# The static order of five engines written anew in a fused attention and expert kernel

## What was changed

Only the order of calls in the lists of GpSimd, ScalarE, VectorE and TensorE changes, and the number, size and place of the filler products, two of which now stand behind an explicit wait for a maximum. No function, tile or bank changes.

```diff
@@ gpsimd
             exponent()
+            zeros()
             rsqrt('P', 0)
+            load_cast(w1, 'w1', w1_cast)
             rsqrt('P', 1)
             values(0)
+            load_cast(w3, 'w3', w3_cast)
+            values(1)
+            rsqrt('M', 0)
             load_cast(w2, 'w2', w2_cast)
-            values(1)
-            load_cast(w1, 'w1', w1_cast)
-            load_cast(w3, 'w3', w3_cast)
-            rsqrt('M', 0)
-            zeros()
             rms_k(0)
+            rsqrt('M', 1)
             rms_k(1)
-            rsqrt('M', 1)
             rsqrt('Q', 0)
-            last_weights()
+            add_o_bias(0)
             query_weights()
             rms_q(0)
-            add_o_bias(0)
-            add_o_bias(1)
             rsqrt('Q', 1)
             rms_q(1)
+            add_f_bias(0)
             rsqrt('F', 0)
+            add_o_bias(1)
+            last_weights()
+            add_f_bias(1)
             rsqrt('F', 1)
-            add_f_bias(0)
-            add_f_bias(1)
...
@@ scalar
             turned(x2nT, x2nT_out, x2nT_kept, 0)
+            keep_norm(0)
+            exp_gate(0)
             squares(k_tok, square_k, ssq_k, k_taken, k_ssq, 0)
-            exp_gate(0)
-            squares(k_tok, square_k, ssq_k, k_taken, k_ssq, 1)
-            keep_norm(0)
             raw_first(1)
             tanh_experts(0, 0)
+            tanh_shared(0)
+            squares(k_tok, square_k, ssq_k, k_taken, k_ssq, 1)
             tanh_experts(0, 1)
-            tanh_shared(0)
             turned(x2nT, x2nT_out, x2nT_kept, 1)
+            exp_gate(1)
             keep_hidden(0, 0)
+            keep_hidden(0, 1)
             keep_norm(1)
...
             turned(x3nT, x3nT_out, x3nT_kept, 1)
+            max1_rows(0, 0)
             squares(q_tok, square_q, ssq_q, q_taken, q_ssq, 1)
-            max1_rows(0, 0)
             exp_second(0, 0)
...
@@ vector
             ln_apply('P', 0)
             ln_moments('P', loaded[1], 16, 1)
-            ln_apply('P', 1)
             max_first(0, 0, 0)
             max_first(0, 0, 1)
             max_first(0, 0, 2)
+            ln_apply('P', 1)
             max_first(0, 0, 3)
...
             k_bias(0)
+            gate(0)
+            diagonal(rrms_k, diag_k, k_rrms, k_diag, 0)
+            divide_first(1)
             k_bias(1)
-            gate(0)
-            divide_first(1)
-            diagonal(rrms_k, diag_k, k_rrms, k_diag, 0)
-            diagonal(rrms_k, diag_k, k_rrms, k_diag, 1)
             add_first(1)
...
             hidden(1, 0)
             q_bias(0)
+            silu(1, 1)
+            q1_weigh(0)
             hidden(1, 1)
+            diagonal(rrms_q, diag_q, q_rrms, q_diag, 0)
             shared_hidden(1)
-            diagonal(rrms_q, diag_q, q_rrms, q_diag, 0)
-            q1_weigh(0)
+            pair_second_queries(0)
             add_experts(1)
-            pair_second_queries(0)
             ln_moments('Q', x2_done, nth(x2_done, 1), 1)
             ln_center('Q', 1)
             max_second(0, 0)
             max_second(0, 1)
             max_second(0, 2)
+            max1_split(0, 0)
             q_bias(1)
-            max1_split(0, 0)
+            max_second(0, 3)
+            max1_split(0, 1)
             q1_weigh(1)
-            max_second(0, 3)
             diagonal(rrms_q, diag_q, q_rrms, q_diag, 1)
-            max1_split(0, 1)
             pair_second_queries(1)
...
@@ tensor
             score_pair(1, 0, 1)
+            busy_for_scores(1, 0, 2)
+            pe.wait_ge(max0, nth(max0, 0, 4))
+            keep_busy(1, sc[3])
             busy_again(0, 0, 0)
+            score_pair(1, 0, 2)
             again_scores(0, 0, 1)
-            score_pair(1, 0, 2)
             again_scores(0, 0, 0)
             score_pair(1, 0, 3)
             turn_max_first(0)
+            pe.wait_ge(max0, nth(max0, 0, 7))
+            keep_busy(1, up[0])
             busy_again(0, 0, 2)
+            again_max(0, 0, 0)
+            again_max(0, 0, 1)
             again_scores(0, 0, 2)
             again_scores(0, 0, 3)
-            again_max(0, 0, 0)
-            again_max(0, 0, 1)
...
             again_max(1, 0, 0)
+            turn_raw_first(0)
             again_max(1, 0, 1)
             again_max(1, 0, 2)
-            turn_raw_first(0)
-            keep_busy(1, gen[1], 256)
+            again_max(1, 0, 3)
+            turn_back_first(0)
+            again_scores(1, 1, 3)
             again_scores(1, 1, 1)
+            again_scores(1, 1, 2)
             again_scores(1, 1, 0)
-            again_scores(1, 1, 2)
-            again_scores(1, 1, 3)
-            turn_back_first(0)
-            again_max(1, 0, 3)
             again_max(1, 1, 0)
             again_max(1, 1, 1)
             again_max(1, 1, 2)
-            keep_busy(1, gen[1], 256)
             again_max(1, 1, 3)
             keys(0)
-            keys(1)
             turn_norm('M', 0, x2nT_out)
             apply_first(1, 0)
             gate(0)
             apply_first(1, 1)
-            keep_busy(1, up[0])
+            keys(1)
+            turn_raw_first(1)
             routed_up(0, 0)
-            turn_raw_first(1)
+            turn_back_first(1)
+            shared(0)
+            keep_busy(2, sc[0], 256)
+            routed_up(0, 1)
             values(0)
-            turn_back_first(1)
-            routed_up(0, 1)
-            values(1)
-            shared(0)
-            turn_hidden(0, 0)
             turn_norm('M', 1, x2nT_out)
             gate(1)
-            routed_up(1, 0)
+            values(1)
+            turn_hidden(0, 0)
             turn_hidden(0, 1)
             expert_down(0)
+            routed_up(1, 0)
             routed_up(1, 1)
-            turn_scaled(k_tok, diag_k, k_diag, kT_out, 0)
-            shared(1)
             turn_norm('Q', 0, x3nT_out)
             queries(0)
+            turn_scaled(k_tok, diag_k, k_diag, kT_out, 0)
             turn_scaled(k_tok, diag_k, k_diag, kT_out, 1)
             turn_hidden(1, 0)
+            shared(1)
             turn_hidden(1, 1)
+            turn_queries(0)
             expert_down(1)
-            turn_queries(0)
             score_second(0)
...
             again_max_second(0, 0)
-            keep_busy(1, sc[3])
+            again_second(0, 1)
+            turn_max_second(0, 1)
             turn_queries(1)
-            turn_max_second(0, 1)
-            again_second(0, 1)
+            keep_busy(1, sc[2], 256)
             again_max_second(0, 1)
...
             again_max_second(1, 1)
+            keep_busy(2, up[0])
             output(0)
             apply_second(1)
-            keep_busy(1, up[0])
-            keep_busy(1, up[0], 256)
+            keep_busy(2, up[0])
             turn_norm('F', 0, x4nT_out)
```

More of the change, by code:

```diff
@@ L473, in _ @@
             pair_queries(0, 0)
+            pair_queries(0, 1)
             turned(ctxT, ctxT_out, ctxT_kept, 0, ctx_banks)
-            pair_queries(0, 1)
+            early_copy()
+            turned(ctxT, ctxT_out, ctxT_kept, 1, ctx_banks)
+            pair_keys(1, 0)
+            pair_keys(1, 1)
             pair_queries(1, 0)
-            pair_keys(1, 0)
-            turned(ctxT, ctxT_out, ctxT_kept, 1, ctx_banks)
-            pair_keys(1, 1)
+            pair_queries(1, 1)
             max0_rows(0)
-            pair_queries(1, 1)
             exp_first(0, 0, 0)
@@ L490, in _ @@
             max0_rows(1)
-            early_copy()
             exp_first(1, 0, 0)
@@ L500, in _ @@
             turned(x2nT, x2nT_out, x2nT_kept, 0)
+            keep_norm(0)
+            exp_gate(0)
             squares(k_tok, square_k, ssq_k, k_taken, k_ssq, 0)
-            exp_gate(0)
-            squares(k_tok, square_k, ssq_k, k_taken, k_ssq, 1)
-            keep_norm(0)
             raw_first(1)
             tanh_experts(0, 0)
+            tanh_shared(0)
+            squares(k_tok, square_k, ssq_k, k_taken, k_ssq, 1)
             tanh_experts(0, 1)
-            tanh_shared(0)
             turned(x2nT, x2nT_out, x2nT_kept, 1)
+            exp_gate(1)
             keep_hidden(0, 0)
+            keep_hidden(0, 1)
             keep_norm(1)
-            exp_gate(1)
-            keep_hidden(0, 1)
             tanh_experts(1, 0)
+            turned(x3nT, x3nT_out, x3nT_kept, 0)
             tanh_experts(1, 1)
+            squares(q_tok, square_q, ssq_q, q_taken, q_ssq, 0)
             keep_keys(0)
-            turned(x3nT, x3nT_out, x3nT_kept, 0)
+            tanh_shared(1)
             keep_keys(1)
-            squares(q_tok, square_q, ssq_q, q_taken, q_ssq, 0)
-            tanh_shared(1)
             keep_hidden(1, 0)
@@ L772, in _ @@
             k_bias(0)
+            gate(0)
+            diagonal(rrms_k, diag_k, k_rrms, k_diag, 0)
+            divide_first(1)
             k_bias(1)
-            gate(0)
-            divide_first(1)
-            diagonal(rrms_k, diag_k, k_rrms, k_diag, 0)
-            diagonal(rrms_k, diag_k, k_rrms, k_diag, 1)
             add_first(1)
+            ln_moments('M', x1_done, nth(x1_done, 1), 1)
```

(41 more changed lines are left out.)

## The program it belongs to

```python
x = x + L0_xattn(layernorm(x), ctx, ctx)      # 8 heads of 16 rows, softmax over 256 columns
x = x + L0_ffn(layernorm(x))                  # 8 routed experts, top 2 by sigmoid + bias, 1 shared
x = x + L1_xattn(layernorm(x), ctx, ...)      # 16 heads; q = rms_norm(linear(x)), k_img, v_img, o
x = x + linear(layernorm(x), weight * scale_weight[:, None]) + bias
# x, ctx: (16, 128, 256) float32; of L1's keys only the 128 context rows (the image part) exist
...
def attention(q, k, v):
    scores = jnp.einsum('bqhd,bkhd->bhqk', q, k) * scale
    probs = jax.nn.softmax(scores, axis=-1)
    return jnp.einsum('bhqk,bkhd->bqhd', probs, v)
...
    h = jax.nn.silu(xb @ w1e.T) * (xb @ w3e.T)
    oe = (h @ w2e.T).astype(routed.dtype)
    out_r = out_r + jnp.where((expert_ids == e)[:, None], oe, 0.0)
```

## The kernel as it stood

| quantity | value |
|---|---|
| time, median of 3 runs | 80.73 us (79.73 to 82.16) |
| profiled execution's own time | 80.04 us |
| its span (slowest core; all cores 77.7 to 78.3) | 78.3 us |
| TensorE busy | 63.5 us, 81% of the span |
| VectorE busy | 52.3 us, 67% |
| ScalarE busy | 34.0 us, 43% |
| GpSimd busy | 17.5 us, 22% |
| chain that ended last, by share | issue 35%, PE 32%, DVE 13%, POOL 8%, ACT 8% |

### One profiled run, no edit

How to read it: one execution, slowest core, us unless ns; L and a number is a source line. 1 busy time by engine, 2 the same in 40 slices (tenths; PEclk the granted TensorE clock), 3 DMA queues, 4 the chain that set the end, 5 groups by cost and what they waited for, 6 DMA issues and landing times.

```text
span 78.3 us, 1561 instructions; the slowest of 8 cores (77.7 to 78.3 us)
## 1 busy us (share of the span) xinstructions
PE 63.5 (81%) x573; PEld 38.5 (49%) x579; DVE 52.3 (67%) x148; ACT 34.0 (43%) x89; POOL 17.5 (22%) x44
## 2 busy tenths in 40 slices
PE   3996799789999999999799894778698999919340
PEld 2352222535434555658465673666386855707120
DVE  5344799998033561699997999779834993693340
ACT  0049720386916676536737718211675057010100
POOL 1014770000000153303000866260300000400640
PEclk9999999999999999999999999999999999999997
DMA  0910841699996798300000000000000000000012
GB/s 16 230 65 14 275 128 69 146 184 182 155 165 109 180 201 308 124 0 13 0 0 0 0 0 0 0 8 0 0 0 0 8 0 0 0 0 0 4 43 91
DMA packets 2167, 5.32 MB, mean 68 GB/s; under 512 B 368, under 2 KB 880, under 8 KB 2160
## 3 DMA queue, kind: packets, MB, share of 16 engines
q1 hardware_dynamic: 1728, 3.65, 17.2%
q0 software_dynamic: 432, 1.57, 12.5%
HBM read 6.54 MB, written 0.26 MB: 87 GB/s over the span
## 4 chain that ended last, share of the span: by engine, by line
issue 35%; PE 32%; DVE 13%; POOL 8%; ACT 8%; POOLq 0%; ACTq 0%
PE gen L842 5%; ACT probs L468 4%; DVE h_tok L680 3%; PE gen L1095 3%; PE up L1005 3%; PE gen L953 3%; PE gen L1100 2%; DVE rec L727 2%; PE gen L1025 2%; PE gen L837 2%; PE gen L1019 2%; PE sc L1066 1%; POOL rstdP L296 1%; PE up L1066 1%; POOL w L346 1%
## 5 line engine op out<-in xcount | busy, mean ns | idle before, releaser
L601 DVE TENSOR_REDUCE nmax<-sc 128x2 f32<-128x512 f32 x12 | 7.4, 682 | 0.3 <-PE sc L892 0.3
L849 PE MATMUL sc<-idle 128*128 128x512 bf16 (+1 forms) x16 | 6.0, 525 | 1.8 <-DVE idle L565 1.2
L892 PE MATMUL sc<-k_pair,xnP 32*128 32x512 f32 x24 | 5.8, 635 | 0.6 <-ACT k_pair L393 0.6
L712 DVE TENSOR_REDUCE nmax<-sc 128x4 f32<-128x512 f32 x6 | 3.8, 684 | 2.1 <-PE sc L1055 1.7
L292 POOL TENSOR_SCALAR veM<-mvM 128x1 f32<-128x1 f32 x2 | 0.4, 189 | 19.7 <-DVE mvM L550 19.7
L434 ACT ACTIVATE probs<-sc 128x512 f32<-128x512 f32 x6 | 3.3, 607 | 3.2 <-PE sc L939 3.2
L849 PEld LDWEIGHTS sc<-idle 128*128 128x128 bf16 x17 | 2.0, 125 | 5.1 <-issue 1.9
L953 PE MATMUL gen<-probs,val 128*32 128x256 f32 x64 | 4.3, 385 | 0.1
L928 PE MATMUL up<-q_pair,xc 32*128 32x512 f32 x12 | 4.2, 637 | 0.1
L292 POOL TENSOR_SCALAR veF<-mvF 128x1 f32<-128x1 f32 x2 | 0.7, 348 | 15.6 <-DVE mvF L550 15.6
L842 PE MATMUL sc<-kvw,ctxT 128*128 128x256 f32 x16 | 4.0, 386 | 0.0
(11 more groups left out here) (187 smaller groups left out, 167.0 us busy)
## 6 DMA issues: line engine op xcount, KB each, us to landing
w<-in_w POOLq DMA_DIRECT2D x3, 512.0 KB, 14.3
rows<-in_rows SPq DMA_DIRECT2D x1, 768.0 KB, 6.6
qof<-in_qof SPq DMA_DIRECT2D x1, 768.0 KB, 8.0
xc<-in_xc SPq DMA_DIRECT2D x2, 256.0 KB, 4.4
kvw<-in_kvw SPq DMA_DIRECT2D x1, 512.0 KB, 4.6
small<-in_small SPq DMA_DIRECT2D x1, 264.0 KB, 4.9
rows<-in_rows SPq DMA_DIRECT2D x1, 256.0 KB, 8.5
out_y<-probs SPq DMA_DIRECT2D x2, 128.0 KB, 2.0
```

What stands on the lines that cost most here:

```text
L601: V.tensor_reduce(nmax0[b][:, j, PAIR * g:PAIR * g + PAIR], score_banks[b][j][g][:, :].rearrange("m (p n) -> m p n", p=PAIR), AX.X, ALU.ma ...
L712: V.tensor_reduce(nmax1[b][:, 4 * r:4 * r + 4], second_banks[b][r][:, :].rearrange("p (h n) -> p h n", h=4), AX.X, ALU.max, negate=True).t ...
L849: mm(out[:, 0:columns], idle[:, 0:128], idle[:, 0:columns], start=True, stop=True)
L892: mm(score_banks[b][j][g][:, :], pair_rows(xn["P"][b], g)[:, j * 128:(j + 1) * 128], pair_rows(k_pair[b], g)[:, :, :].rearrange("r p n -> ...
```

## On the chip

Change in run time: -4.1%.

The changed kernel took 76.94 us (median of 4 runs, 76.79 to 77.08) against 81.31 us for the kernel before beside it (79.73 to 82.16); the ratio is 0.959, interval 0.948 to 0.970. Two of the four runs behind the 81.31 were in a slower state of the chip that comes and goes whatever the kernel, so the ratio leaves them out.

A forecast was written before the change was run, and what follows sets the result against it. No engine alone but a chain passing between engines was taken to set the end, so only waits could shrink. 80.7 - 0.5 - 0.9 - 0.1 + 0.3 = 79.5 us, 79.3 with less queueing at the start; range 77.4 to 81.2.

The forecast's parts named there:

- within 2%: Whole kernel: the case that the time changes by no more than 2% either way, given chance 0.46.
- the first attention: End of the first attention: both turns of batch 0 ahead of repeated scores, 1.0 us earlier, of which 0.5 us kept.
- less queueing at the start: Start of the kernel: slightly less queueing, taking the forecast from 79.5 to 79.3 us.
- the two turns that lead to x1: TensorE, batch 0, first attention: turns put ahead of four repeated scores, making x1, its norm and the gate 1.0 us earlier.
- VectorE from 35 to 45 us: VectorE, nearly full in that stretch: only 0.5 us of the first attention's 1.0 us was kept.
- an even trade: TensorE: batch 1's key product, about 1.0 us, moves back; batch 1's turns gain, the first expert product loses about as much.
- The second attention, 0.9 us: Query of batch 1: earlier maxima reductions and splits, with transposed queries ahead of the down product, give about 0.9 us.
- GpSimd's bias addition: Query of batch 1: 0.72 us output bias ahead of the norm's variance, ready 51.57, started 51.66; little really lost.
- The tail, +0.1 and -0.3 us: Kernel end: first output skips a 1.47 us wait, gaining only 0.1 us; two fillers may cost 0.3 us at the second value product.
- The way to be slower: TensorE's strict list, both attentions: waiting fillers and turns stall scores 1 us each, giving 82.5 us; slower by over 2%, chance 0.14.

## Looking back

### Why the prediction had the direction right and the size wrong

The forecast was 79.3 us in a range of 77.4 to 81.2, with "within 2%" the likeliest case. The kernel took 76.94 us, 0.5 us under the range, and 4.1% faster by ratio; counted from the 80.7 us that the forecast starts from, that ratio gives 77.4 us, the very end of the range. Of the 2.4 us between forecast and result about 1.0 us is that start: the 80.7 us was the median of three runs from 79.73 to 82.16 us, and later medians of the same kernel are 79.6 to 79.8 us. The other 1.4 us is gain that the sum lacked: it had 1.4 us, and 2.7 to 2.8 us was measured. The step that went wrong is the first attention, where 0.5 us was forecast and 1.84 us came. The 0.2 us for less queueing at the start had no row behind it, and no run shows it.

**The main cause.** The new order removes waits behind neighbours in the engines' lists, most of them ahead of the point where batch 1's first attention is added (its x1). From the first row maximum to x1 of batch 1 the trace lost 1.84 us (25.91 to 24.07), and behind it 0.83 us; together 2.67 us at the last addition. The causes shown one by one are two in TensorE's list: short maximum products behind long scores (0.59 us at x1 of both batches when only that was changed) and the turns of batch 0 behind scores (0.86 us at x1 of batch 0, 0.19 us at x1 of batch 1). With the reordering of the first attention alone the kernel took 78.19 us against 79.78, with that of everything behind it alone 78.82. At x1 of batch 0 the two single changes add up to 1.45 us, the whole of the 1.43; at x1 of batch 1 they add up to 0.78 of the 1.28 us that the first attention's reordering gave. The other 0.50 us lies in moves that no run took apart: the new place of fillers and of the two explicit waits, the order of batch 1's repeated scores, ScalarE's pairings and row copy, and GpSimd's memsets and casts.

**A term that was missing: semaphores behind row tiles.** The prediction counted nothing ahead of the two turns that lead to x1. The largest single piece found was there. TensorE's 0.28 us maximum product ran at 14.90 us beside repeated scores of 32 rows that were issued ahead of it, and ScalarE's exp, which needs only the product, began at 16.03, when the scores had ended. Four swapped lines, nothing else, brought that exp 0.81 us forward and the kernel to 79.13 us against 79.78 (ratio 0.990). The Trainium skill, "TensorE: Matmul & The Clock Gate", section "The mechanism", says that matmuls run beside each other in tiles and still finish in the order of issue; the trace agrees, as the exp began within 0.05 us of the end of the last earlier score. In starting, the rows of this trace don't keep that order: the product started at 14.90 us, ahead of the last part of an earlier score at 15.39.

**A wrong discount: VectorE from 35 to 45 us.** The prediction counted 1.0 us of lead at x1 of batch 0 from its two turns and kept 0.5, since VectorE is nearly full from 35 to 45 us. The lead passed that stretch whole. With the first attention's reordering alone it was 1.28 us at x1 of batch 1 and 1.29 us at the end. In seven of the eight kernels traced, the distance from x1 of batch 1 to the last addition is 40.82 or 40.83 us with the old lists behind it and 40.00 or 40.01 with the new; the eighth, with the early turned query, has 42.45. Nearly full as it was, VectorE delayed nothing further, since all its work came earlier by the same amount. What did eat a lead was TensorE's list ahead of x1 of batch 1, which the prediction had named only as an even trade: with the two turns of batch 0 moved alone, x1 of batch 0 came 0.86 us earlier and the end 0.19 us (79.54 us against 79.78), the norm's turn standing behind 1.99 us of key products; with the key product of batch 1 moved behind too, the end was as before (79.71 against 79.62), since that product then stood ahead of batch 1's own turn. So the two turns, all that the prediction had counted in this place, gave 0.19 us by themselves and not 0.5. The changed kernel moves batch 1's turn ahead of the expert product as well. That these moves need each other fits the 0.45 us at x1 of batch 1 that appear only with both halves of the change (1.84 us, against 1.28 and 0.11 alone); the exact set wasn't run by itself.

**The second attention, 0.9 us: size about right, the stated reason incomplete.** The reordering behind the first attention gives 0.82 us behind x1 of batch 1 when it is run alone. The prediction named earlier maxima splits and the turned query ahead of the down product. From before to after the first maximum indeed starts 0.57 us earlier relative to x1 of batch 1 (17.82 to 17.25). The experts' sum of batch 1 (x2) comes 0.40 us later, and the maximum follows it in 1.40 us instead of 2.37, since the 0.61 us copy of the turned query no longer stands between them and a 0.37 us wait for scores is gone. The reduction of group 3, which the prediction had named, follows the first maximum 0.45 us sooner (2.61 us against 3.06). But moving the turned query ahead alone made the kernel slower, 81.16 us against 79.62: its weighting and diagonal then stand ahead of the shared expert's hidden values, x2 of batch 1 came 1.40 us later on a core that kept its clock, and on some cores TensorE's clock fell. The prediction had judged the move of GpSimd's bias addition as worth little, by the variance behind it; that row says nothing of VectorE, where the diagonal took 0.74 us beside that addition and 0.28 us without it. What this is worth wasn't run by itself, and how the 0.82 us divides among the late moves stays open.

**The tail, +0.1 and -0.3 us: the loss did not come.** The output projection was gated by VectorE's product (61.69 + 0.42 = 62.11) and began at 62.17 in spite of two fillers of 0.60 us ahead of it, so they filled a wait. The second value product, which they might have delayed, began 1.06 us behind the output projection instead of 1.29, and the last addition came 9.07 us behind that product in both kernels, so the 0.1 us of gain didn't come either. The last addition stayed bound by TensorE, as forecast; its wait for the earlier GpSimd sum went, without a share in the end.

**The way to be slower.** Fillers and turns that stall scores behind them were priced at 82.5 us. In the change TensorE does wait 0.48 us before the second turn, and with the two turns moved alone x1 of batch 1 came no later for such a wait, but 0.19 us earlier. A loss of about this kind came in the version with the early turned query alone, where TensorE waited 0.53 us for the query's diagonal and longer than before for the hidden values: 1.5 us in all, of which 0.64 us is on a core at full clock and the rest goes with the clock.

### What to carry to other kernels

In a kernel like this, follow one late milestone of each batch through every trace and keep the distances: a lead that reaches the batch that sets the pace was kept to the end here, and one on the other batch was worth little until its partner moved. In TensorE's list put the short product that an engine is waiting for ahead of long row-tile products that nobody needs yet, even where they would run beside each other. A good order is a set of moves: one of them alone can gain nothing or lose, so a failed single move doesn't condemn the set.

### What the runs showed of the hardware that was not expected

A TensorE product's semaphore came with the end of the products issued before it: ScalarE waited 0.88 us for a product of 0.28 us, and 0.81 us of that went with the order of four lines. The semaphore itself is dated 0.71 us behind the product's end by its row before, and at that end with the lines swapped.

VectorE's single-source operations on SBUF took longer beside GpSimd: the diagonal 0.74 us against 0.28 us, and the normalization of x1 0.70 us with GpSimd's memsets beside it against 0.41 us with the memsets moved to the start:

```profile
27.79 0.19 POOL L341 MEMSET val<- 128x128 f32 x1
27.87 0.70 DVE L554 TENSOR_SCALAR xnM<-x,mvM,rstdM 128x256 f32<-128x256 f32 x1 [0.96 <-POOL rstdM L296]
```

```profile
26.07 0.41 DVE L554 TENSOR_SCALAR xnM<-x,mvM,rstdM 128x256 f32<-128x256 f32 x1 [0.96 <-POOL rstdM L296]
```

The first fence is the kernel before, the second the one after. The Trainium skill, "SBUF — State Buffer", section "SBUF: two separate sides", says that VectorE in a two-port mode and GpSimd hold one shared pair of ports in turn, each for a whole instruction. The trace is in keeping with it for the diagonal, which in the kernel before ended at 49.17 us, about when GpSimd's 0.72 us addition did (49.08), and for the normalization, which ended at 28.57 us, the last memset at 28.42; in which mode VectorE ran them no row shows.

A core's granted clock stood at the level of 1.2 GHz from 50 to 53 us, after idle times of 1.40 and 0.53 us on TensorE, in a kernel that differs from the one before by the order of a few calls; core 0 of the same execution, with idle times of 1.41 and 0.53 us at the same places, stayed at 2.4 GHz.
